# A two-layer graph network on one core: block outputs among the late products, and reordered folds and merges

**Trace summary.** How to read it: one execution, slowest core, us unless ns; L and a number is a source line. 1 busy time by engine, 2 the same in 40 slices (tenths; PEclk the granted TensorE clock), 3 DMA queues, 4 the chain that set the end, 5 groups by cost and what they waited for, 6 DMA issues and landing times.

```text
span 2194.0 us, 44371 instructions
## 1 busy us (share of the span) xinstructions
PE 1894.7 (86%) x13923; PEld 1418.8 (65%) x13924; DVE 1653.8 (75%) x5083; ACT 931.7 (42%) x1604; POOL 1525.4 (70%) x1597
## 2 busy tenths in 40 slices
PE   0977889888889999999999988998988889867897
PEld 0764556655666666776767666776766677755676
DVE  8988777886787777776776778777767888874565
ACT  3214656665565555554554433433333333332001
POOL 5777777777777777777777777777777777776000
PEclk9968999999999999999999999999989998877897
DMA  6434545535345445444443443444443343342551
GB/s 161 138 78 127 202 147 174 175 114 170 108 131 176 113 129 177 126 124 133 121 118 108 112 125 91 123 136 116 123 133 103 92 128 89 78 115 53 197 169 45
DMA packets 177187, 278.56 MB, mean 127 GB/s; under 512 B 89223, under 2 KB 129463, under 8 KB 171114
## 3 DMA queue, kind: packets, MB, share of 16 engines
q1 hardware_dynamic: 122060, 140.18, 20.5%
q0 software_dynamic: 50016, 76.92, 15.9%
q10 hardware_dynamic: 4896, 58.72, 6.9%
HBM read 185.63 MB, written 90.04 MB: 126 GB/s over the span
## 4 chain that ended last, share of the span: by engine, by line
POOL 56%; issue 21%; PE 10%; DVE 7%; DMA 3%; ACT 1%; POOLq 1%; DVEq 1%; SPq 0%; ACTq 0%
POOL gat L748 56%; PE apply_ps L1024 2%; PE count_ps L1002 2%; DMA gat<-node_table,idx 2%; PE w_ps L989 1%; PE agg_ps L1011 1%; PE hid_ps L1024 1%; DVE h_all L1439 1%; DVE hot L1410 1%; DVE acc L1427 1%; PE hid_ps L980 1%; PE count_ps L1024 1%; DMA arena<-edge_flat 1%; PE count_ps L1173 1%; ACT stage_words L858 1%
## 5 line engine op out<-in xcount | busy, mean ns | idle before, releaser
L748 POOL DMA_INDIRECT gat<-node_table,idx x1563 | 1508.0, 965 | 483.9 <-issue 480.8
L858 ACT ACTIVATE stage_words<-count_ps 128x490 f32 (+6 forms) x1208 | 658.2, 545 | 882.0 <-PE count_ps L1002 774.8
L1439 DVE TENSOR_SCALAR h_all<-iota,num_now 128x490 f16<-128x490 f16 (+6 forms) x1568 | 620.9, 396 | 47.9 <-PE count_ps L1002 40.6
L989 PE MATMUL w_ps<-w2t_sb,arena 97*128 97x96 f32 x3136 | 470.4, 300 | 196.3 <-DVE arena L1510 194.8
L989 PEld LDWEIGHTS w_ps<-w2t_sb,arena 97*128 97x128 f32 x3136 | 447.2, 216 | 248.5 <-DVE arena L1510 226.6
L1002 PE MATMUL count_ps<-h_all 128*128 128x490 f16 (+6 forms) x2416 | 567.2, 342 | 20.9 <-ACT stage_words L858 13.5
L1441 DVE TENSOR_SCALAR h_all<-iota,num_now 128x256 f16<-128x256 f16 (+1 forms) x1568 | 447.9, 286 | 0.0
L1510 DVE TENSOR_TENSOR arena<-w_ps,gat 128x768 f32<-128x768 f32 x196 | 186.7, 952 | 233.9 <-DMA gat<-node_table,idx 233.6
L1002 PEld LDWEIGHTS count_ps<-h_all 128*128 128x128 f16 x2416 | 222.1, 107 | 212.2 <-issue 109.4
L1011 PEld LDWEIGHTS agg_ps<-hot,arena 128*96 128x96 f32 x3136 | 317.0, 176 | 28.1 <-issue 9.3
L1011 PE MATMUL agg_ps<-hot,arena 128*96 128x96 f32 x3136 | 322.0, 259 | 6.3 <-DVE acc L1452 6.3
(11 more groups left out here) (166 smaller groups left out, 948.9 us busy)
## 6 DMA issues: line engine op xcount, KB each, us to landing
acc<-counts_dram SPq DMA_DIRECT2D x21, 1344.0 KB
gat<-node_table,idx POOLq DMA_INDIRECT x1563
edge_parts<-arena SPq DMA_DIRECT2D x196, 108.0 KB
arena<-edge_parts SPq DMA_DIRECT2D x392, 54.0 KB
arena<-edge_flat SPq DMA_DIRECT2D x49, 288.0 KB
counts_dram<-stage_words ACTq DMA_DIRECT2D x5, 2688.0 KB
counts_dram<-stage_words ACTq DMA_DIRECT2D x4, 3136.0 KB
acc<-counts_dram SPq DMA_DIRECT2D x14, 896.0 KB, 4.7
```

Of the source, the lines that this page charges most:

```text
L748: pool.indirect_dma_start(gat[s][:, j, :], None, table[0], bass.IndirectOffsetOnAxis(ap=idx[s][:, j:j + 1], axis=0)).then_inc(gat_in[s], 16)
L858: nc.scalar.activation(stages[t % 2][:, :, bass.ds(at_column + part * x.nodes, x.nodes)], count_ps[fill % BANKS][:, 0:x.keys].rearrange("p ...
L989: last = nc.tensor.matmul(w_ps[:, j, 0:D], hid[:, j * P:(j + 1) * P], w2t_sb[:, :], start=True, stop=True)
L1439: nc.vector.tensor_scalar(key_hot(v, tile, x), iota16[:, 0:x.keys].rearrange("p (q r) -> p q r", q=Q), now[:, 0, j:j + 1], None, ALU.is_equal)
```

**Timings so far.**

| | us |
|---|---|
| median of three runs | 2192.01 (2191.48 to 2194.95) |
| the profiled execution | 2195.85 |
| its span in the profile | 2194.0 |
| TensorE busy | 1894.7 (86%) |
| VectorE busy | 1653.8 (75%) |
| GpSimd busy | 1525.4 (70%) |
| ScalarE busy | 931.7 (42%) |

**Reference program.**

```python
# x: 6250 x 96, src and dst: 200000 (dst sorted), edge_attr: 200000 x 17
def layer0(x, src, dst, edge_attr):
    h = relu(edge_attr @ W1.T + b1)
    msg = (h @ W2.T + b2) * x[src]
    agg = segment_sum(msg, dst, 6250)
    return relu(x @ Ws.T + bs + agg @ Wn.T + bn)

def layer1(x, src, dst):
    out = segment_sum(x[src] @ W + b, dst, 6250)
    deg = clip(segment_sum(ones(200000), dst, 6250), 1.0, None)
    return out / deg[:, None]

x = x + layer0(relu(layernorm(x)), src, dst, edge_attr)
x = x + layer1(relu(layernorm(x)), src, dst)
```

**Change tried.** An output block is computed within the late rounds, two rounds behind the last turn that reaches it (`FINISH`, `WHOLE`, `OUTPUT`), where six of the seven blocks find a place; the seventh stays behind the last merge. Its sums are read from `acc[1]` itself, without ScalarE's copy, and its result goes through two buffers. In a round VectorE does both folds first, then the one-hots and the addition of the piece before; a merge is three matmuls into one range of 256 columns, and one addition instead of two. Pieces of seven tiles are taken into the slots from 180 on, which gives 65 early pieces where there were 61; four of the 35 late pieces (turns 0, 9, 10 and 11) have 7 tiles where they had 14. The load of `x` for the output moves ahead of the later loads of counts. Preparation has 18 more small instructions on VectorE, and the general path (taken for other data) computes the outputs again.

```diff
-    if clash or not now or max(sizes) < 2 * Q:
+    if clash or not now or max(sizes) < (2 * Q if AT < 180 else Q):
...
+FINISH = {6: 7, 5: 11, 4: 16, 3: 21, 2: 25, 1: 30}
+WHOLE = {k: max(r for r in range(1, len(LATE)) if k not in FINISH or LATE[r][0] < FINISH[k]) for k in ORDER}
+OUTPUT = {k: min(WHOLE[k] + 2, len(LATE)) for k in ORDER}
...
-                pe.wait_ge(merge_added, 2 * event) if event > 0 else None
-                for m in range(CHUNKS):
-                    last = nc.tensor.matmul(merge_ps[:, SPAN[m]], folds[u][:, m, :], select[u][:, SPAN[m]], start=True, stop=True)
-                last.then_inc(merged, 1)
+                if event > 0:
+                    pe.wait_ge(merge_added, event)
+
+                common = NEAR[1][0]
+                nc.tensor.matmul(merge_ps[:, common:CW], folds[u][:, 1, :], select[u][:, SPAN[1]], start=True, stop=False)
+                nc.tensor.matmul(merge_ps[:, common:P], folds[u][:, 0, :], select[u][:, common:P], start=False, stop=True)
+                nc.tensor.matmul(merge_ps[:, 0:common], folds[u][:, 0, :], select[u][:, 0:common], start=True, stop=True).then_inc(merged, 1)
...
             for r in range(len(LATE)):
                 late_apply(r, 0)
+                late_apply(r, 1)
                 if r > 0:
                     merge(len(EVENTS) + r - 1, 1 + (r - 1) % 2)
-                late_apply(r, 1)
+                for n, k in enumerate(ORDER):
+                    if r == OUTPUT[k]:
+                        pe.wait_ge(merge_added, len(EVENTS) + WHOLE[k] + 1)
+                        last_products(n, k)
...
             def merge_add(event, t):
                 base = dve.value_load(turn_base[0:1, t:t + 1], min_val=0, max_val=FRONT + NPAD)
-                for m in range(CHUNKS):
-                    if event > 0 or m > 0:
-                        dve.wait_ge(merge_added, 2 * event + m)
-                    to = acc[1][:, bass.ds(base + NEAR[m][0], NEAR[m][1] - NEAR[m][0])]
-                    nc.vector.tensor_tensor(to, to, merge_ps[:, SPAN[m]], ALU.add).then_inc(merge_added, 1)
+                if event > 0:
+                    dve.wait_ge(merge_added, event)
+                to = acc[1][:, bass.ds(base, CW)]
+                nc.vector.tensor_tensor(to, to, merge_ps, ALU.add).then_inc(merge_added, 1)
...
                 if r > 0:
                     fold(2 * event, u, banks[2 * r % len(banks)])
+                    fold(2 * event + 1, u, banks[(2 * r + 1) % len(banks)])
                     select_nodes(event, LATE[r][0], u)
                     dve.wait_ge(merged, event)
                     merge_add(event - 1, LATE[r - 1][0])
-                    fold(2 * event + 1, u, banks[(2 * r + 1) % len(banks)])
+                for n, k in enumerate(ORDER):
+                    if r == OUTPUT[k] + 1:
+                        if n == 0:
+                            dve.wait_ge(x_fin_in, 16)
+                        output(n, k)
```

More of the change, by code:

```diff
@@ L263, in gnn_program @@
         unit_i = parts1_words[:, 4 * NUM:4 * NUM + UNITS].bitcast(I32)
-        x_out = parts1_words[:, 0:TILES * D].rearrange("p (t d) -> p t d", d=D)
         acc_rows = [sb("acc0", [P, W + NPAD + W])[:, :], sb("acc1", [P, FRONT + NPAD + CW])[:, :]]
@@ L282, in gnn_program @@
         column_node = sb("column_node", [P, TURNS * CHUNKS])
-        node_now = sb("node_now", [P, CHUNKS])
         num_now = [sb(f"num_now{u}", [P, 2, J]) for u in range(2)]
         bad = sb("bad", [1, 8], I32)
-        wide_f = sb("wide_f", [1, 24])
+        wide_f = sb("wide_f", [1, 48])
         idx = [sb(f"idx{s}", [P, J], I32) for s in range(S)]
@@ L328, in gnn_program @@
                 *[stages[1][:, u * HALF_TILES:(u + 1) * HALF_TILES, :] for u in range(2)]]
-        at2 = [stage_words[0][0:D1, u * Q * P:(u + 1) * Q * P].rearrange("p (q n) -> p q n", n=P) for u in range(2)]
         hid_ps = ctx.enter_context(nc.psum_tensor("hid_ps", [P, 2 * HALF], F32))
@@ L338, in gnn_program @@
         trans_ps = apply_ps[:, :].rearrange("p (q n) -> p q n", n=P)
-        node2_ps = [node_ps, w_ps]
         iota_ps = w_ps[:, 0:3, D:P]
         some_ps = agg_ps[:, W:W + MID * D].rearrange("p (q d) -> p q d", d=D)
-        merge_ps = agg_ps[0:D1, W:W + FAR]
+        merge_ps = agg_ps[0:D1, W:W + CW]
         banks = [apply_ps[:, 0:R * D1], *[hid_ps[:, u * HALF:u * HALF + R * D1] for u in range(2)], *[t[:, 0:R * D1] for t in count_ps]]
@@ L454, in gnn_program @@
         products_done = sem("products_done")
-        node_copied = sem("node_copied")
         selected = sem("selected")
@@ L461, in gnn_program @@
         x_fin_in = sem("x_fin_in")
-        f_copied = sem("f_copied")
         f_done = sem("f_done")
@@ L467, in gnn_program @@
         out_ready = sem("out_ready")
-        out_written = sem("out_written")
+        out_written = [sem(f"out_written{u}") for u in range(2)]
         r_go = sem("r_go")
@@ L491, in nodes, with written @@
             return t.rearrange("(t p) d -> p t d", p=P)
+        def written(n):
+            return 16 * (n // 2 + 1 + (n % 2 == 0 or n >= BLOCKS))
         def block_loads(n):
@@ L662, in _ @@
             store_block(BLOCKS - 1, ORDER[-1])
+            sp.wait_ge(x1_out, 16 * BLOCKS)
+            sp.wait_ge(counted, FILL0[GROUPS])
+            sp.dma_start(h_all[:, 0:TILES * D], x1_dram).then_inc(x_fin_in, 16)
             stage_done_with(1)
@@ L665, in _, with store_output @@
                 load_counts(r)
+            def store_output(n, k):
+                o, t0 = (xb, rb)[n % 2], k * Q
+                full = Q if k < BLOCKS - 1 else Q - 1
+                sp.wait_ge(out_ready, n + 1)
+                sp.dma_start(nodes(out[t0 * P:(t0 + full) * P, :]), o[:, 0:full, :]).then_inc(out_written[n % 2], 16)
+                if k == BLOCKS - 1:
+                    sp.dma_start(out[(TILES - 1) * P:N, :], o[0:LAST, Q - 1, :]).then_inc(out_written[n % 2], 16)
+            between = [k for k in ORDER if OUTPUT[k] + RING + 1 < len(LATE) - 1]
             for r in range(RING, len(LATE) - 1):
@@ L668, in _ @@
                 load_counts(r)
[L669 to L672, removed]
+                for n, k in enumerate(between):
+                    if r == OUTPUT[k] + RING + 1:
+                        store_output(n, k)
+            for n, k in enumerate(ORDER):
+                if k not in between:
+                    store_output(n, k)
             sp.wait_ge(bad_ready, 1)
@@ L679, in _ @@
                 sp.wait_ge(x_fin_in, 16)
+                for n in (BLOCKS - 2, BLOCKS - 1):
+                    sp.wait_ge(out_written[n % 2], written(n))
                 sp.sem_inc(r_go, 1)
@@ L705, in _ @@
                 sp.wait_ge(r_group, 2 * GROUPS + 1)
+                for n, k in enumerate(ORDER):
+                    store_output(BLOCKS + n, k)
+                for n in (2 * BLOCKS - 2, 2 * BLOCKS - 1):
+                    sp.wait_ge(out_written[n % 2], written(n))
             sp.wait_ge(place_row, 16)
[L708 to L714, removed]
+            for n in (BLOCKS - 2, BLOCKS - 1):
+                sp.wait_ge(out_written[n % 2], written(n))
         @program.gpsimd
@@ L937, in _ @@
                     update(BLOCKS + k, k)
[L939 to L947, removed]
         @program.tensor
@@ L1111, in _, with last_products @@
                     merge(n, 0)
+            def last_products(n, k):
+                if n > 0:
+                    pe.wait_ge(f_used, n)
+                else:
+                    pe.wait_ge(dve_up, (BLOCKS - 1) * DVE_STEPS + 2)
+                for q in range(Q):
+                    column = FRONT + (k * Q + q) * P
+                    last = nc.tensor.matmul(w_ps[:, q, 0:D1], acc[1][:, column:column + P], w_sb[:, :], start=True, stop=True)
+                last.then_inc(f_done, 1)
             for r in range(len(LATE)):
                 late_apply(r, 0)
+                late_apply(r, 1)
                 if r > 0:
                     merge(len(EVENTS) + r - 1, 1 + (r - 1) % 2)
-                late_apply(r, 1)
+                for n, k in enumerate(ORDER):
+                    if r == OUTPUT[k]:
+                        pe.wait_ge(merge_added, len(EVENTS) + WHOLE[k] + 1)
+                        last_products(n, k)
             merge(len(EVENTS) + len(LATE) - 1, 1 + (len(LATE) - 1) % 2)
+            for n, k in enumerate(ORDER):
+                if OUTPUT[k] == len(LATE):
+                    pe.wait_ge(merge_added, len(EVENTS) + WHOLE[k] + 1)
+                    last_products(n, k)
             pe.wait_ge(bad_ready, 1)
@@ L1121, in _ @@
             with pe.If(wide > 0):
-                pe.wait_ge(merge_added, 2 * (len(EVENTS) + len(LATE)))
+                pe.wait_ge(merge_added, len(EVENTS) + len(LATE))
                 pe.sem_inc(r_go, 1)
@@ L1166, in _ @@
                     window_sums(it, r_gat[:, :, 0:R * D1].rearrange("p j (r d) -> p j r d", r=R), D1, r_hot)
[L1168 to L1178, removed]
+                pe.wait_ge(sums_ready, 1)
```

(49 more changed lines are left out.)

**Predicted.** Bound by GpSimd's gathers up to about 2008 us, then late products and tail count: 2192 - 23 (tail) - 12.5 (rounds) + 13 (inserted blocks) = 2169.5; a slightly shorter round makes it 2168 us. Range 2160 to 2177.

**Outcome.** New time over old: 0.992, so faster.

| | before, us | after, us |
|---|---|---|
| median | 2193.01 (2191.48 to 2194.95, 4 runs) | 2175.45 (2172.99 to 2178.12, 4 runs) |
| span of the profiled execution | 2194.0 | 2174.5 |

The change makes the kernel faster: ratio 0.992, 95% interval 0.9903 to 0.9937, a gain of 17.6 us of the medians and 19.5 us between the two profiles.

A forecast was written before the change was run, and what follows sets the result against it.

The forecast's parts named there:

- the step that failed: Up to about 2008 us: GpSimd's gathers bind the kernel (busy 79.4 of 105 us just before); no change to them forecast.
- The tail: Behind the last addition: six of seven output blocks move into the rounds, 32.6 us falls to 9.5, 23 us gained.
- The round: Late round of seven tiles: second fold leaves the ring, one wider addition replaces two; 2.87 falls to about 2.6 us.
- the ring of dependent steps: Late round of 2.87 us: merge 0.81, about 0.7 until the addition, two additions 0.82, second fold, which releases next merge.
- The pieces: Four seven-tile pieces move into slots 182 to 189 and hide beside gathers; four of nine fourteen-tile late rounds become short.
- The inserted blocks: Six output blocks moved into the late rounds: 2.2 us added each, 13 us, as VectorE has no room left.
- The other side: Late rounds: blocks stop both engines about 5.5 us, three-matmul merges drive a round to 3.4; near 2205 us; slower: chance 0.03.

**Why the prediction was right, and which step of it was wrong.**

The forecast was 2168 us, in a range of 2160 to 2177; measured were 2175.45 us. The direction and the main cause were right; the step that failed is the one that put nothing at all on the stretch of the gathers.

**The main cause.** The kernel became faster because six of seven output blocks no longer stand in sequence behind the last addition, and because the late rounds became shorter by about what these six blocks put into them. The tail, from the last addition of a merge to the end, fell from 32.56 to 9.38 us. Moving the outputs alone shortened the tail by 22.9 us but lengthened the rounds by 16.2 us, and 5.5 us of time came out. The new order of folds, merges and additions alone, with its wider merge and single addition, shortened the rounds by 12.5 us, and 9.9 us came out. With both and the four small pieces the rounds are as long as before (112.7 against 113.9 us), and nearly the whole of the shorter tail is kept.

**The tail.** Forecast: 9.5 us remain, 23 gained. Measured: 9.38 us remain, 23.2 gained. Of its terms, the last block's products took 3.30 us at a granted clock of 0.50 (forecast 1.5 to 3), VectorE's steps 2.3 us from 2168.48 to 2170.77 us (forecast 2.3), and the end behind them 3.7 us (forecast 4.3): two small misses that offset each other.

**The round.** Forecast: the second fold leaves the ring of dependent steps, and a round of seven tiles, from merge to merge, falls from 2.87 to about 2.6 us. Measured: 2.41 us. The mechanism was right: the merge no longer waits, and with the new order alone TensorE is busy 98.9 of 101.4 us. The size was off: this step was worth 12.5 us in the rounds, where the forecast's own terms give it about 6.3. The third matmul of a merge cost no more: from a merge's start to the next apply it is 0.66 us, before it was 0.65.

**The pieces.** Forecast: four of nine long rounds become short, about 6.2 us of the sum (4 x (4.15 - 2.6)), and the work hides in the slots, the groups in which GpSimd gathers. Measured: 4.9 us in the rounds, and without the pieces the gathers did not end earlier (2030.2 against 2028.2 us). Both forecast gains of the rounds together were 12.5 us; with 12.5 us from the order and 4.9 from the pieces they measured 17.4.

**The inserted blocks.** Forecast: 2.2 us each, 13 us, since VectorE has no room left. Measured: 2.7 us each, 16.1 to 16.2 us, in two comparisons, with the new order and without it. The reason was wrong too. With the new order VectorE is busy 58.8 of the 101.4 us of the rounds, and it is TensorE that has no room: the block's products hold it for 1.78 us, and after VectorE's 2.3 us for the output TensorE stood idle for 0.9 us before the next merge, until the addition behind the output was done. Over the six blocks, with the new order, TensorE worked 12.2 us more and stood idle 3.9 us more.

**The other side.** The forecast also named a case near 2205 us, in which each block stops both engines for 5.5 us and the third matmul drives a round to 3.4 us; its own terms add up to about 2213 us. Neither condition came: a block cost 2.7 us, a round 2.41.

**The step that failed.** "What counts is the late products and the tail": the stretch up to there was taken to be bound by the gathers, to about 2008 us, and therefore to stay as it was. Before the change the last gather ended at 2021.5 us, and after it at 2028.2 us, 6.7 us later, because the same 1563 gathers ran 6.4 us longer in sum, with their idle time within 0.4 us. A gather is not of constant length: it takes about 0.945 us, and more when it falls together with certain instructions of VectorE. With 94 more subtractions of 128x576 on VectorE, all operands in SBUF, the gathers' sum rose by 11.3 us; with 94 of them cut to 8 columns, which leaves part of the edge attributes out, it fell by 20.9 us, and the time from 2175 to 2155 us. The gathers themselves were not altered. Of the 6.4 us, 3.0 are a median gather of 0.947 instead of 0.944 us, and the unchanged kernel shows both values; 3.4 us are 153 long gathers where there were 126. The Trainium skill, "SBUF — State Buffer", section "Who interferes with whom", says that a VectorE instruction with two SBUF inputs contends with a GpSimd instruction that reads SBUF. The trace agrees: a gather reads its indices from SBUF, and where three such subtractions ran, the gathers beside them took 1.21 and 1.28 us instead of 0.94. It does not happen each time: of 101 gathers that overlapped such a subtraction before the change, 42 ran long.

**Luck.** That the time lies in the range is in part luck. Behind the last group 26.1 us were gained in the two profiles, against a forecast of 22.5 (12.5 + 23 - 13): the rounds gave 4.9 us more than forecast, the blocks cost 3.2 us more, and 1.8 us came ahead of the first round, where the forecast had nothing. The other way went the 6.6 us by which that stretch began later, and for these the forecast had nothing either.

**What stays open.** That the gathers' length depends on VectorE is shown; which part of the change makes more of them collide is not. The long gathers were 31.8 and 31.7 us too long in two executions of the kernel before, and 35.2 to 38.6 us with the outputs alone, the order alone, all but the pieces and the whole change. The first two alter different instructions up to the last gather: the outputs add only some preparation of VectorE at the start, the order only the merges. So a plain cost of one of these parts does not explain it. A shift of VectorE's work against the gathers would; it was not tested by itself. What sets the median gather to 0.944 or 0.947 us is open as well.

**What to carry to other kernels.**

Look in a repeating loop for the ring of dependent steps before adding up busy time: here TensorE was busy 103.7 of 113.9 us in the rounds, and yet taking a fold and one of two additions out of the ring gave 0.46 us a round. Serial work behind a loop can move into it, but ask which engine limits the loop: here the blocks made the rounds 16 us longer where the tail lost 23 us, and 16 where it lost 21 us with the shorter round. And an engine that sets the pace by itself need not be untouched by its neighbours: when VectorE's work changes beside a stream of GpSimd gathers, compare the summed duration of the gathers, not only their waits, and take a second profile of the unchanged kernel, here 2.5 us apart in that sum.

**What the runs showed of the hardware.**

The gathers run long beside some instructions of VectorE and not beside others. Subtractions with all operands in SBUF added 0.15 us each to the long gathers when 94 were added back to back, and 0.19 us each as they stood in the kernel (from cutting 94). `hot<-w_ps,rel`, with one operand in PSUM, overlapped 257 gathers in the kernel before and left 249 of them at most 0.03 us above 0.945 us. With the subtractions cut, `arena<-w_ps,gat`, also with one operand in PSUM, overlapped 226 gathers and none ran long. That the source of the operands makes the difference fits these counts; no run changed it for one instruction alone. In all eight profiles the end of the last gather less the gathers' sum is 513.4 to 513.8 us: everything that moves this stretch moves within the gathers themselves.

After the change the clock granted in the tail is still only 0.50, the lower of its two levels (1.2 GHz), though the tail is three and a half times shorter. TensorE stood idle for 2.63 us ahead of the last merge, and in this time the granted clock fell from 1.00 to 0.50; it stood idle again for 1.25 us ahead of the last products; these took 3.30 us, against 1.78 us within the rounds at a granted clock of 0.97. The timeline of the kernel after:

```profile
2162.32 1.03 PE L1061 MATMUL agg_ps<-hot 128*97 128x224 f32 x2 [2.63 <-DVE acc L1452]
...
2165.14 3.30 PE L1134 MATMUL w_ps<-w_sb,acc 97*128 97x97 f32 x14 [1.25 <-DVE acc L1452]
```
